# Conditioning, norm, router and mask of the first FFN taken by groups of 512 tokens

## The diff under test

- Each stage ahead of the first FFN is done for one group of 512 tokens at a time. Groups 0 and 1 are prepared first. Groups 2 and 3 are prepared by pieces that stand between the matmuls of the first FFN, from hidden unit 2 and from hidden unit 13 on.
- Tokens and profile weights come in group by group on one queue, and the profile vectors travel with the profile weights in one transfer. The constants have semaphores of their own.
- The mean is taken by two matmuls over both halves of the features, in place of a sum on GpSimd and one matmul. The variance is taken with the squares as stationary operand and one column of constants, 8 matmuls per group, each 128 tokens to a column; the sum of squares on GpSimd is gone. The scale is spread by a matmul of a broadcast column and the identity.
- Two first products, not four, are done ahead of the first mask; group 1's router stands behind them, group 1's transposes behind the second mask.
- The first FFN's loops are written out. VectorE prepares the padding rows, which GpSimd then writes to memory, behind the first FFN and no longer ahead of it.

The diff, cut to its core: loads, the order on ScalarE, the choice of blocks and the order on VectorE, GpSimd, and TensorE. Lines that it takes out are left out where the kernel above shows them.

```diff
+        PREPARED_FROM = {2: 2, 3: 13}
+        def prep_banks(g):
+            return (bank[4], bank[5]) if g == 0 else (bank[6], bank[7])
...
+        def load_profile(queue, b):
+            prof = queue.value_load(ids_sb[0:1, b:b + 1], min_val=0, max_val=PROFILES - 1)
+            queue.dma_start(cond_raw[:, b, :], cond_w[bass.ds(prof, 1), :, :].rearrange("a p n -> p (a n)")).then_inc(cond_in[b // 2], 16)
...
-            sp.wait_ge(ids_in, 16)
-            load_profiles(sp, 0)
+                if g == 0:
+                    sp.wait_ge(ids_in, 16)
+                for b in range(2 * g, 2 * g + 2):
+                    load_profile(sp, b)
...
+            x_high(0)
+            cond_w_high(0)
+            x_high(1)
+            cond_w_high(1)
+            act.wait_ge(con_in, 16)
+            act.activation(ident_r[:, :], ident, ACT.Sqrt)
+            neck(0)
+            x_high(2)
+            neck(1)
+            cond_w_high(2)
+            squares(0)
+            split_hi(0, 0, 0)
+            deviation(0)
+            split_hi(0, 0, 1)
+            squares(1)
+            normed(0)
+            split_hi(0, 0, 2)
+            deviation(1)
+            split_hi(0, 0, 3)
+            normed(1)
+            blocks_off(0)
+            act.activation(ident_r[:, :], ident, ACT.Copy).then_inc(ident_done, 1)
+            def prepare(g, t):
+                if t == 0:
+                    neck(g)
+                if t == 3:
+                    squares(g)
+                if t == 5:
+                    deviation(g)
+                if t == 7:
+                    normed(g)
+                if t == 10:
+                    blocks_off(g)
...
+            for g in range(GROUPS):
+                for u in range(FC):
+                    t = g * FC + u
+                    hidden(t, u, l0_ready, l0_hi)
+                    if u == 2 and g:
+                        x1_high(g - 1)
+                    if t == 2:
+                        blocks_off(1)
+                    if t == 3:
+                        x_high(3)
+                    if t == 4:
+                        cond_w_high(3)
+                    prepare(2, t - PREPARED_FROM[2])
+                    prepare(3, t - PREPARED_FROM[3])
+                    if g == GROUPS - 1 and u >= UNITS:
+                        split_hi(W_SH, 1, u - UNITS)
             act.wait_ge(type_logits_done, 1)
             act.activation(gv_t, gv_t, ACT.Exp).then_inc(type_exp_done, 1)
...
+            def top_blocks(g):
+                A = prep_banks(g)[0]
+                dve.wait_ge(router_ready, g + 1)
+                if g:
+                    dve.wait_ge(off_ready, g)
+                by_token = [P, GT, BLOCKS]
+                link(dve.tensor_tensor(l0_logits, A[:, GT:GT + GT * BLOCKS].rearrange("p (t e) -> p t e", e=BLOCKS),
+                                       vec[:, V_RBIAS:V_RBIAS + BLOCKS].unsqueeze(1).to_broadcast(by_token), ALU.add))
+                link(dve.tensor_reduce(l0_max, l0_logits, AX_X, ALU.max))
+                for i in range(GT):
+                    last = dve.tensor_scalar(l0_logits[:, i, :], l0_logits[:, i, :], l0_max[:, i:i + 1], EXP_UNDERFLOW,
+                                             ALU.subtract, ALU.max)
+                link(last)
+                for i in range(GT):
+                    last = dve.max(l0_top[:, i, :], l0_logits[:, i, :])
+                link(last)
+                for i in range(GT):
+                    last = dve.max_index(l0_index[:, i, :], l0_top[:, i, :], l0_logits[:, i, :])
+                link(last)
+                by_choice = [P, GT, BLOCKS, TOPK_BLOCKS]
+                link(dve.tensor_tensor(is_top, con[:, C_IOTA:C_IOTA + BLOCKS].unsqueeze(1).unsqueeze(3).to_broadcast(by_choice),
+                                       l0_index[:, :, 0:TOPK_BLOCKS].unsqueeze(2).to_broadcast(by_choice), ALU.is_equal))
+                link(dve.tensor_reduce(blocked, is_top, AX_X, ALU.add))
+                dve.tensor_scalar(blocked, blocked, -1.0, 1.0, ALU.mult, ALU.add).then_inc(blocked_done, 1)
+            x_low(0)
+            cond_w_low(0)
+            x_low(1)
+            cond_w_low(1)
+            neck_low(0)
+            x_low(2)
+            conditioned(0)
+            neck_low(1)
+            centred(0)
+            cond_w_low(2)
+            conditioned(1)
+            inverse(0)
+            split_lo(0, 0, 0)
+            centred(1)
+            normed(0)
+            split_lo(0, 0, 1)
+            inverse(1)
+            dve.wait_ge(vec_in, 16)
+            top_blocks(0)
+            normed(1)
+            def prepare(g, t):
+                if t == 0:
+                    neck_low(g)
+                if t == 1:
+                    conditioned(g)
+                if t == 3:
+                    centred(g)
+                if t == 5:
+                    inverse(g)
+                if t == 6:
+                    normed(g)
+                if t == 8:
+                    top_blocks(g)
...
+            for g in range(GROUPS):
+                for u in range(FC):
+                    t = g * FC + u
+                    hidden(t, u, l0_hi, l0_lo)
+                    if u == 1 and g:
+                        x1(g - 1)
+                    if u == 2 and g:
+                        x1_low(g - 1)
+                    if t == 0:
+                        top_blocks(1)
+                    if t == 3:
+                        x_low(3)
+                    if t == 4:
+                        cond_w_low(3)
+                    prepare(2, t - PREPARED_FROM[2])
+                    prepare(3, t - PREPARED_FROM[3])
+                    if g == GROUPS - 1 and UNITS <= u < UNITS + 2:
+                        split_lo(W_SH, 1, u - UNITS)
+            dve.wait_ge(types_in, 32)
+            link(dve.memset(pad_rows[:, :, :], 0.0))
+            dve.tensor_copy(pad_rows[:, :, D].bitcast(I32), ic[:, 0:SUBS]).then_inc(pad_rows_done, 1)
...
+            normed_low(0)
+            split_set(0, 0)
+            for g in range(1, GROUPS):
+                normed_low(g)
+            split_set(W_SH, W_SH % 2)
             pool.wait_ge(pad_rows_done, 1)
             slots = routed_x.rearrange("(n u p) r -> p n u r", u=SUBS, p=P)
             for u in range(SUBS):
                 pool.dma_start(slots[:, :, u, :], pad_rows[:, u, :].unsqueeze(1).to_broadcast([P, SLOTS // TILE, ROW])).then_inc(pads_in, 16)
-            for w in range(1, W_EX):
+            for w in range(W_SH + 1, W_EX):
                 split_set(w, w % 2)
...
+            def prep_z(g):
+                A = prep_banks(g)[0]
+                pe.wait_ge(cond_w_lo_done, g + 1)
+                pe.wait_ge(x_lo_done, g + 1)
+                if g >= 2:
+                    pe.wait_ge(blocked_done, g)
+                for i in range(2):
+                    b = 2 * g + i
+                    for c in range(DC):
+                        at = b * CW + c * NECK
+                        last = product(A[:, i * SEQ:(i + 1) * SEQ], (w_hi[:, 1, at:at + NECK], w_lo[:, 1, at:at + NECK]),
+                                       (act_hi[:, c, cols(b, SEQ)], act_lo[:, c, cols(b, SEQ)]), c == 0, c == DC - 1)
+                last.then_inc(z_ready, 1)
+            def prep_y(g):
+                A, B = prep_banks(g)
+                pe.wait_ge(z_lo_done, g + 1)
+                if g >= 2:
+                    pe.wait_ge(block_x_done, g)
+                for i in range(2):
+                    b = 2 * g + i
+                    for c in range(DC):
+                        at = b * CW + DC * NECK + c * P
+                        last = product((B, A)[c][:, i * SEQ:(i + 1) * SEQ], (w_hi[:, 1, at:at + P], w_lo[:, 1, at:at + P]),
+                                       (act_hi[:, 0, cols(b, SEQ)], act_lo[:, 0, cols(b, SEQ)]), True, True)
+                last.then_inc(up_ready, 1)
+            def prep_mean(g):
+                B = prep_banks(g)[1]
+                pe.wait_ge(y_done, 2 * DC * (g + 1))
                 for c in range(DC):
+                    last = pe.matmul(B[:, :], mean_w, Y[:, c, cols(g)], start=(c == 0), stop=(c == DC - 1))
+                last.then_inc(mean_ready, 1)
+            def prep_var(g):
+                A = prep_banks(g)[0]
+                pe.wait_ge(sq_done, g + 1)
+                for i in range(GT):
+                    for c in range(DC):
+                        last = pe.matmul(A[:, i:i + 1], square[:, g % 2, c, i * P:(i + 1) * P], con[:, C_MEAN:C_MEAN + 1],
+                                         start=(c == 0), stop=(c == DC - 1))
                 last.then_inc(var_ready, 1)
+            def prep_scale(g):
+                B = prep_banks(g)[1]
+                pe.wait_ge(rstd_done, g + 1)
+                pe.wait_ge(dev_done, g + 1)
+                for i in range(GT):
+                    last = pe.matmul(B[:, i * P:(i + 1) * P], rstd[:, g % 2, i:i + 1].to_broadcast([P, P]), ident, start=True, stop=True)
+                last.then_inc(rstd_ready, 1)
```

(172 more changed lines are left out.)

190 lines of the change are left out of this document (60 added, 130 removed).

## What the kernel has to compute

```python
# first step, x of shape (8, 256, 256); one of 8 profiles per batch
z = relu(einsum('bsh,bhk->bsk', hidden, down_w[profile_ids]) + bd)      # neck of 128
y = hidden + einsum('bsk,bkh->bsh', z, up_w[profile_ids]) + bu
mu = mean(y); var = mean(square(y - mu))
xn = (y - mu) * rsqrt(var + EPS) * g + b

prob = softmax(xn @ router_w.T + router_b)                # 16 blocks
_, idx = top_k(prob, 4)
mask = zeros((n, 16), bool).at[arange(n)[:, None], idx].set(True)
h = relu(where(mask[:, :, None], xn @ w1b + b1b, 0))      # 16 blocks of 64
x = x + h @ w2 + b2

# second step: three shared dense layers and two typed experts with a gate,
# then a mixture of 8 experts, 2 for each token
x = x + _L1_ffn_ref(_L1_cond_ref(x, ...), ...)
```

## Where the time went without the edit

| | us |
|---|---|
| time, median of 3 executions | 1001.86 |
| lowest, highest | 998.78, 1003.59 |
| profiled execution: time, span | 1004.32, 1002.6 |
| TensorE matmul busy in the span | 912.2 (91%) |
| VectorE busy | 538.9 (54%) |
| ScalarE busy | 489.3 (49%) |
| GpSimd busy | 260.5 (26%) |
| mean granted TensorE clock | 0.957 |

### Profiler output for the unedited kernel

How to read it: one execution, slowest core, us unless ns; L and a number is a source line. 1 busy time by engine, 2 the same in 40 slices (tenths; PEclk the granted TensorE clock), 3 DMA queues, 4 the chain that set the end, 5 groups by cost and what they waited for, 6 DMA issues and landing times.

```text
span 1002.6 us, 16110 instructions
## 1 busy us (share of the span) xinstructions
PE 912.2 (91%) x5966; PEld 834.4 (83%) x5966; DVE 538.9 (54%) x910; ACT 489.3 (49%) x795; POOL 260.5 (26%) x156
## 2 busy tenths in 40 slices
PE   0378999999999999999999999993699999999995
PEld 0368677788888888889999999992599999999995
DVE  2578433332223224324467667754577777777772
ACT  2352522232234223223455555531688888888882
POOL 1464030010001000000112333333044544444553
PEclk9986999999999999999999999995699999999998
DMA  7122979030004102001455655503578888888872
GB/s 219 64 84 81 232 218 242 1 95 0 0 1 150 60 0 68 18 0 43 154 179 155 185 178 182 189 33 126 178 221 231 230 227 233 230 237 226 228 193 32
DMA packets 56035, 135.86 MB, mean 136 GB/s; under 512 B 9491, under 2 KB 26515, under 8 KB 55988
## 3 DMA queue, kind: packets, MB, share of 16 engines
q1 hardware_dynamic: 42242, 105.69, 34.6%
q0 software_dynamic: 12800, 28.50, 12.5%
q10 hardware_dynamic: 946, 1.03, 0.4%
HBM read 105.40 MB, written 29.79 MB: 135 GB/s over the span
## 4 chain that ended last, share of the span: by engine, by line
PE 85%; DVE 5%; DMA 4%; SPq 1%; POOL 1%; issue 1%; ACT 1%; POOLq 0%; ACTq 0%; DVEq 0%
PE bank L1033 26%; PE bank L1035 26%; PE bank L1034 26%; DMA cvec<-in_cond_v 2%; PE bank L1098 1%; PE bank L1355 1%; DVE w_lo L575 1%; DMA big<-routed_x 1%; DMA out<-big 1%; PE bank L1292 1%; PE bank L1088 1%; PE bank L1273 1%; POOL big L940 1%; PE bank L1201 1%; DMA routed_x<-rows,small 1%
## 5 line engine op out<-in xcount | busy, mean ns | idle before, releaser
L1033 PE MATMUL bank<-act_hi,w_hi 128*128 128x256 f32 (+2 forms) x896 | 289.3, 323 | 40.6 <-DVE w_lo L575 37.4
L564 DVE SCALAR_TENSOR_TENSOR h_lo<-bank,h_hi 128x512 fp32r<-128x512 f32 x192 | 132.2, 690 | 284.4 <-ACT h_hi L360 284.2
L1035 PE MATMUL bank<-act_hi,w_lo 128*128 128x256 f32 (+2 forms) x896 | 284.5, 318 | 0.0
L1034 PE MATMUL bank<-act_lo,w_hi 128*128 128x256 f32 (+2 forms) x896 | 284.5, 317 | 0.0
L360 ACT ACTIVATE h_hi<-bank 128x512 fp32r<-128x512 f32 x192 | 114.3, 597 | 327.4 <-PE bank L1035 266.1
L1033 PEld LDWEIGHTS bank<-act_hi,w_hi 128*128 128x128 f32 x896 | 174.3, 195 | 51.2 <-DVE w_lo L575 37.4
L1033 PE MATMUL bank<-h_hi,w_hi 128*128 128x256 f32 (+1 forms) x528 | 184.2, 349 | 5.4 <-DVE h_lo L580 3.6
L1034 PEld LDWEIGHTS bank<-act_lo,w_hi 128*128 128x128 f32 x896 | 174.5, 195 | 10.2
L1035 PEld LDWEIGHTS bank<-act_hi,w_lo 128*128 128x128 f32 x896 | 174.2, 194 | 10.2
L1035 PE MATMUL bank<-h_hi,w_lo 128*128 128x256 f32 (+1 forms) x528 | 177.6, 336 | 0.0
L1034 PE MATMUL bank<-h_lo,w_hi 128*128 128x256 f32 (+1 forms) x528 | 177.4, 336 | 0.0
(11 more groups left out here) (165 smaller groups left out, 966.6 us busy)
## 6 DMA issues: line engine op xcount, KB each, us to landing
raw<-in_w_moe SPq DMA_DIRECT2D x92, 512.0 KB, 4.8
raw<-in_w_ex SPq DMA_DIRECT2D x64, 512.0 KB, 4.2
routed_x<-rows POOLq DMA_DIRECT2D x2, 8385.0 KB, 42.5
raw<-in_w_sh SPq DMA_DIRECT2D x12, 512.0 KB, 4.4
big<-routed_x SPq DMA_DIRECT2D x22, 258.0 KB, 3.8
big<-in_moe_b SPq DMA_DIRECT2D x23, 128.0 KB, 5.4
big<-in_xT SPq DMA_DIRECT2D x4, 512.0 KB, 14.2
raw<-in_w_l SPq DMA_DIRECT2D x4, 512.0 KB, 15.3
```

What stands on the lines that cost most here:

```text
L564: dve.scalar_tensor_tensor(h_lo[:, u % RING, :], bank[u % RING][:, :], 0.0, h_hi[:, u % RING, :].bitcast(F32), ALU.max, ALU.subtract).then ...
L1033: pe.matmul(out, a_hi, b_hi, start=start, stop=False, skip_group_check=True)
L1034: pe.matmul(out, a_hi, b_lo, start=False, stop=False, skip_group_check=True)
L1035: return pe.matmul(out, a_lo, b_hi, start=False, stop=stop, skip_group_check=True)
```

## A guess before measuring

Ahead of the first FFN a serial chain, not one busy engine, was taken as the bound. 38 - 27 - 3 - 6 left 2 us, up to 20; predicted 996 us, nearer that gain's low end, between 982 and 1008.

## Timing with the edit

Run time went down by 1.0%.

| | before | after |
|---|---|---|
| time, median of 5 executions, us | 1001.86 | 991.69 |
| lowest, highest, us | 998.78, 1003.88 | 989.36, 997.61 |
| ratio of times, 95% interval | | 0.9899, 0.9870 to 0.9929 |
| profiled execution: span, us | 1002.6 | 995.8 |
| first mask, us | 103.8 | 64.9 |

The kernel became 1.0% faster. The profiled execution of the changed kernel was the slowest of its five (997.61 us), so the spans differ by 6.8 us where the medians differ by 10.2. Two marks in the traces are used from here on: the first mask matmul, with which the first FFN can go on, and the first product of the shared layers, behind which TensorE has the same products to do in both programs.

What follows compares the result with a forecast made beforehand.

Steps and rivals of the forecast that it cites:

- The start: Ahead of the first FFN: group 0's first matmul near 15 us, first mask at about 66 us, 38 us earlier.
- The chain from there to the mask: Serial chain from group 0's first matmul to the first mask: about 50 us, with durations from the earlier profile.
- The moved passes: Preparation of groups 2 and 3 inside the first FFN's matmuls: about 13.5 us a group, 27 us given back.
- the counted sum: Gain over the kernel before: 38 - 27 - 3 - 6 leaves 2 us.
- up to 20 if the moved passes are shorter: Upper case of the gain: up to 20 us if the chain or the moved passes are shorter than counted.
- The waits: TensorE in the first FFN: 5 us at group 1's transposes for VectorE's choice, 1 or 2 at other in-order waits.
- the two products fewer ahead of the mask: Two fewer first products of the first FFN done ahead of the first mask: 3 us given back.
- The stages behind: After the first FFN: full of TensorE work, should only shift; padding writes move into them, where weights have room.

## Afterwards

### Why the prediction was right, and which term was mis-sized

**The cause of the outcome.** The kernel got 1.0% faster (991.69 us against 1001.86, ratio 0.9870 to 0.9929) because inputs arrive earlier and because half of the preparation moved from a stretch in which TensorE was partly idle and partly at half clock (not busy for 49.3 of the first 103.8 us, and at a granted clock of 0.50 from 70 to 93 us) to one in which it is full at full clock. Before, all 2048 tokens were prepared ahead of the first mask matmul, with which the first FFN can go on, at 103.8 us; now two groups of four are, and the first mask comes at 64.9 us, 38.9 us earlier. The first FFN, from there to the first product of the shared layers, grew from 92.3 to 121.0 us, 28.7 us. The rest, 10.2 us, is the gain at that product in these traces, 185.9 us against 196.1. With groups 2 and 3 prepared ahead too, by the same passes, the first mask came at 101.7 us and the kernel took 1011.85 us, 0.8% more than before the change: preparing by groups does not pay without putting two of them among the FFN's matmuls. There the two groups cost 20.5 us; ahead of the FFN they cost 36.8 us, of which 5.4 us were idle time and at most 10.2 us (an estimate from the mean granted clock of 0.73) were lost to the clock.

**The start, forecast at 66 us for the first mask: right in number (64.9), partly by luck.** The first matmul came at 11.4 us, earlier than the 15 forecast; in five other programs with the same order up to that point it came at 11.1 to 16.0 us. The chain from there to the mask was counted at about 50 us and took 53.5 us, but it was another chain. ScalarE works in order and rounds the profile weights of group 1 ahead of the first conditioning result of group 0, so the next product waited 11.3 us, for profiles that landed at 20.8 us, and started only at 25.6. The prediction did not have this wait; the rest of the chain took 42.2 us, less than it had counted. The early inputs are still a condition of the gain: when the first rounding waited for all profiles, the first matmul was at 37.4 us, the first mask at 76.9 us and the time 1008.94 us, 0.7% above the kernel before.

**The moved passes, counted at 13.5 us a group and 27 us in all: the term that was mis-sized.** They cost 20.5 us, the difference between the FFN with them (121.0 us) and the FFN without them when all groups were prepared ahead (100.5 us). The sizes of the small passes had been taken from passes at half clock and not scaled by enough: 64 router passes in 13.8 us are 0.215 us each, and I counted 3 us for 16. Between the FFN's matmuls 16 router passes took 1.85 us, 16 variance passes 1.84 and 8 scale passes 1.05, where 3, 3 and 2 had been counted, 6.5 us less for the two groups. This is most of why the counted sum left 2 us, and the measured one 10 at the shared layers. The prediction had seen the direction ("up to 20 if the moved passes are shorter") and its 996 us lay 4 us above the median.

The Trainium skill, in "TensorE: Matmul & The Clock Gate", section "What's actually happening", calls the throttled state the default, from which activity releases the clock. By that rule passes among busy matmuls run at 2.4 GHz; the trace of the changed kernel agrees, with a granted clock of 1.00 from 75 to 185.9 us. Other rows differ, and they decide: in the kernel before, the granted clock was 0.50 from 70 to 93 us though TensorE was busy all that time, and with the moved passes doubled it fell to 0.50 three times between the FFN's matmuls without idle time.

**The waits, counted at 6 us, and the two products fewer ahead of the mask, 3 us: right in sum.** TensorE waited 4.3 us at the transposes of group 1 for VectorE's choice of blocks (5 forecast). With these transposes one hidden unit later the wait was 0.2 us and the first shared product came 5.8 us earlier, though the time (990.55 us) did not show it beyond its interval. With all groups prepared ahead, and the same wait and the same two products fewer, the FFN took 100.5 us against 92.3, so all of this costs 8.2 us; 9 were counted. Part of the 8.2 is half clock, which the prediction did not have: in that kernel TensorE worked for about 4.4 us at a granted clock of 0.50 behind the first mask (until 111.2 us), a loss of some 2 us by estimate. So the close sum is partly luck.

**The stages behind, forecast only to shift: nearly.** TensorE's wait at the start of the shared layers grew from 0.4 to 2.7 us, as VectorE now prepares the padding rows and the type weights ahead of the last tokens' sum. A copy of 128 x 2 among them took 2.14 us beside a GpSimd weight split, and 0.17 us before. The waits for the transfers of the routed tokens grew by 1.1 us. The padding writes themselves are neutral: put back ahead of the FFN they left the ratio to the kernel before at 0.9897, beside 0.9899.

**What stays open.** The traces differ by 6.8 us in span and the medians by 10.2, so the 10.2 us at the shared layers are those of one pair of traces, and their match with the medians is a coincidence. The profiled execution of the changed kernel was its slowest. Up to the first mask the same order gave 64.9 us in that trace and 60.0 in another, with VectorE operations of different length beside GpSimd's; that this is the whole spread was not shown. Every difference at the first mask, the 38.9 and the 36.8 us too, carries this uncertainty of 5 us. Nor was it settled how much of the early start reaches the mask: 12.0 of 26 us were lost with it beside the one trace, 16.9 beside the other.

### What to carry to other kernels

Here work that TensorE did in small pieces on a serial chain was dear twice, by the waits and by the half clock: it cost 36.8 us there, and 20.5 us in short runs between large matmuls. Price a moved pass by rows at the clock of the place it moves to. In an in-order queue, look at what stands ahead of the first consumer of an early input, or the input comes early for nothing.

### What the runs showed of the hardware

- **The clock fell without idle time.** With the moved router, variance and scale passes doubled, two runs of 32 small passes lasted 4.06 and 4.22 us, and within each the granted clock fell from 1.00 to 0.50 with TensorE busy throughout; it fell once more 1 us behind a run of 3.64 us, and not behind one of 3.63 us. It stayed at 0.50 for 6.8, 6.7 and 3.1 us, about 8 us lost in all by estimate, mostly in the FFN's matmuls. Behind the runs of 1.85 us of the changed kernel it stayed at 1.00. Ahead of that kernel's first mask it fell at 48 us within 6.2 us of small passes without a gap. In the kernel before it had fallen behind waits at 69.7 us and stayed at 0.50 until 93 us, TensorE busy all that time, 64 router passes among it.
- **Some of VectorE's small operations waited for GpSimd.** Four operations of 128 x 16 (one input tile and a scalar for each partition) took 4.7 us while GpSimd split weights, and 0.65 us while it was idle; with the splits moved behind them they took 0.65 us, and the next group's four, now beside the splits, 3.0 us. A reduction of 128 x 64 beside the same splits took 0.22 us, so not every operation waits. The Trainium skill, "GPSIMD Engine Reference", section "Specifications", says that GpSimd shares its SBUF interfaces with VectorE and contends with some of its instructions; the rows agree. The longest of the small operations took 2.40 us, about the length of one GpSimd split (2.33 us).
